# A two-layer graph network kernel on one core: the stretch ahead of its first gather is re-ordered

## The chip, the core and the metric

One core of one Trainium2 chip runs the whole kernel. The metric is device time in microseconds (us) of one launch; a kernel's time is the median of its runs. The names used below: PE is TensorE, DVE VectorE, ACT ScalarE, POOL GpSimd and SP SyncE, which here only issues DMAs.

## What is computed

The reference takes 3125 nodes with 128 features and 103125 edges, sorted by destination. Layer 0 is graph attention with 8 heads of 16 channels, layer 1 a relational layer with 32 edge types built from 8 bases:

```python
h = maximum(_layernorm(x), 0.0)
# layer 0: W projects h, every node gets 8 source and 8 destination scores
a_src = einsum('nhc,hc->nh', h @ W, att_src);  a_dst = einsum('nhc,hc->nh', h @ W, att_dst)
e = leaky_relu(a_src[src] + a_dst[dst], 0.2)
x = x + segment_sum((h @ W)[src] * softmax_by_dst(e)) + bias0
h = maximum(_layernorm(x), 0.0)
# layer 1: sum over edges by (type, node), then one matrix per type
agg = segment_sum(h[src] * norm, etype * n_nodes + dst)
x = x + relu(einsum('rnd,rdf->nf', agg, W_rel) + h_bias + h @ loop_weight)
```

## The kernel before, in words

Nodes are padded to 3200, that is 25 blocks of 128 (one node per partition) or 5 chunks of 5 blocks (NC = 5, CB = 5, CW = 640). The engines' programs are written out by hand, one function per engine, and meet at semaphores; within an engine the order is the written one.

There are three stretches.

- **The start**, up to the first gather. SP loads the nodes into `xs` (L517), then edge sources, destinations, types and weights (L519 to L526), then constants (L528 to L532); ACT's own queue loads `w_sb` and `att_c` (L723 to L725). POOL makes index tables and masks (L627 to L651) and zeroes 11904 columns of `big` with one memset (L652). DVE takes the layer norm's statistics of a block (L975, L980), and from ACT's square root (L692) the scales `rinv` and `nmr` (L986, L988). It copies the weights into `proj` (L1005, L1007, and after PE's small product L1564 also L1009 to L1011); PE's first transposes wait for the last of these copies (L1565). Then every chunk of nodes goes round four engines: ACT normalises it (L699), PE transposes it (L1557), ACT copies the result to SBUF (L706), PE projects it (L1572) and takes the scores (L1576), ACT copies the projection away (L713, L715), DVE copies the scores and reduces them to an extreme (L1048 to L1054). PE may write the scores of a chunk only when DVE has copied those of the chunk before, since they share one bank (L1574). Apart from that DVE checks the edges (L1018 to L1042): places of destinations within a window, steps from edge to edge, and their largest and smallest values. All the checks end in one flag (L1060 to L1091). With the flag, ACT takes exponentials of the scores (L736, L737), DVE scales the projected rows by them (L1099), and SP stores the rows in five pieces as `table0` (L536).
- **Layer 0's gathers**, 550 indirect DMAs of 128 rows each, issued one by one by POOL (L666). They wait for all of `table0` (L680). DVE, PE and ACT work on their results and on the dense part beside them.
- **Layer 1's gathers**, 706 more (L675), from `table1`, which layer 0 has written.

In the start of the kernel before, the nodes come in two transfers (one chunk, then four), so there are two semaphores, `s_x` and `s_xr`. The statistics of chunks 1 to 4 are taken in one go ahead of one set of scales for 20 blocks (L1013 to L1016), then follow all edge checks, and only then the loop over chunks that takes scores. ACT's and DVE's and PE's loops over chunks are hardware loops over pairs (`pairs`, L473).

Of the kernel before, what the change touches and what calls it, by code (L numbers as in the profile page):

```python
# [5 lines left out]
P = 128  # L6
N, E, D, H, C, R, B = 3125, 103125, 128, 8, 16, 32, 8
TILE = 128
# [4 lines left out]
TT = T  # L13
NI = (NG - 1) // SL
G_LAST = -(-E // TILE) - (NG - 1) * G
W0, S0 = 32, 4
# [3 lines left out]
CB = 5  # L20
# [127 lines left out]
def build(nc, x, src_t, dst_t, dst_r, src_r, typ_r, typ_t, wgt_t, w_att, att_src, att_dst, bias0, basis,  # L148
# [5 lines left out]
    with ctx:  # L154
# [3 lines left out]
        def sem(name):  # L158
            return ctx.enter_context(nc.semaphore(name))
# [173 lines left out]
        s_x = sem("s_x")  # L333
        s_xr = sem("s_xr")
# [138 lines left out]
        def pairs(eng, step):  # L473

            with eng.Fori(0, NC // 2) as i:
                step(i * 2, 0)
                step(i * 2 + 1, 1)
            step(NC - 1, 0)

        def last_chunk(c):  # L480
            return isinstance(c, int) and c == NC - 1
# [29 lines left out]
        EDGE_DMAS = 7  # L511
# [3 lines left out]
        def _(sp):  # L515
            for lo, hi, arrived in ((0, CB, s_x), (CB, NB, s_xr)):
                sp.dma_start(xs[:, lo * D:hi * D].rearrange("p (b f) -> p b f", b=hi - lo),  # L517
                             x[lo * P:hi * P, :].rearrange("(b p) f -> p b f", p=P)).then_inc(arrived, 16)
            sp.dma_start(src_i[:], src_t).then_inc(s_src, 16)  # L519
            sp.dma_start(dst_i, dst_t).then_inc(s_edges, 16)  # L520
            sp.dma_start(basei, dst_t[0, :].partition_broadcast(P)).then_inc(s_edges, 16)
            sp.dma_start(first[:], dst_t[0:1, :]).then_inc(s_edges, 16)
            sp.dma_start(dst_next[0:P - 1, :], dst_t[1:P, 0:XT]).then_inc(s_edges, 16)
            sp.dma_start(dst_next[P - 1:P, :], dst_t[0:1, 1:XT + 1]).then_inc(s_edges, 16)
# [101 lines left out]
        def _(pool):  # L626
# [25 lines left out]
            nc.gpsimd.memset(big[:, 0:HWAT], 0.0).then_inc(s_gset, 1)  # L652
            pool.wait_ge(s_gset, 15)
# [35 lines left out]
        def _(act):  # L689
            def root(variances, blk):  # L690
                act.wait_ge(s_var, variances)
                nc.scalar.activation(rstd[:, blk], mv[:, blk, 1], ACT.Sqrt, bias=eps_t[:],  # L692
                                     scale=1.0).then_inc(s_sqrt, 1)

            def normalise(nth, c, s, col):

                act.wait_ge(s_nmr, nth + 1)
                for k in range(CB):
                    last = nc.scalar.activation(hc[:, s, k * D:k * D + D], xs[:, at(c * CW + k * D, D)], ACT.Relu,  # L699
                                                bias=nmr[:, at(col + k, 1)], scale=rinv[:, at(col + k, 1)])  # L700
                last.then_inc(s_hc, 1)

            def features(c):

                act.wait_ge(s_hcp, c + 1)
                nc.scalar.copy(hcT, bank(0, CW)).then_inc(s_hcT, 1)  # L706

            def prepare(c, s):
                if not last_chunk(c):
                    normalise(1, c + 1, 1 - s, (c + 1) * CB)  # L710
                act.wait_ge(s_prj, c + 1)
                rows = ps[:, 1024:1024 + CB * 256].rearrange("p (b f) -> p b f", b=CB)
# [3 lines left out]
                if not last_chunk(c):  # L716
                    features(c + 1)
# [93 lines left out]
            def normalise_b(p, ordered):  # L811

                act.wait_ge(s_nmr, p + 3)
# [119 lines left out]
            with act.If(general < 1):  # L933
                root(IN_LOOP + NC + 1, slice(0, 2))
                act.wait_ge(s_nmr, IN_LOOP + 3)
# [32 lines left out]
        def _(dve):  # L968
# [28 lines left out]
            dve.wait_ge(s_x, 16)  # L997
            statistics(0, 0, CB, 0)
            scales(0, slice(0, CB))
# [7 lines left out]
            nc.vector.tensor_copy(wT, bank(0, P)).then_inc(s_vset, 1)  # L1007
            dve.wait_ge(s_pset, 2)
# [10 lines left out]
            for place, shared in ((loc0, S0), (loc1, S1)):  # L1019
                nc.vector.tensor_tensor(  # L1020
                    out=place.rearrange("p (k j) -> p k j", j=shared),
                    in0=dst_i.rearrange("p (k j) -> p k j", j=shared),
                    in1=basei.rearrange("p (k j) -> p k j", j=shared)[:, :, 0:1].to_broadcast([P, TT // shared, shared]),
                    op=ALU.subtract).then_inc(s_loc, 1)

            nc.vector.tensor_tensor(out=follow[:, 0, :], in0=dst_next, in1=dst_i[:, 0:XT],
                                    op=ALU.subtract).then_inc(s_loc, 1)
            nc.vector.scalar_tensor_tensor(out=follow[:, 1, :], in0=dst_i[:, 1:XT + 1], scalar=-1.0,
                                           in1=dst_i[:, 0:XT], op0=ALU.add, op1=ALU.subtract).then_inc(s_loc, 1)
            dve.wait_ge(s_gset, 10)  # L1030
            nc.vector.tensor_tensor(out=ahead, in0=first[0:1, BLOCK_TILE:BLOCK_TILE + AHEAD], in1=behind,
                                    op=ALU.subtract).then_inc(s_loc, 1)
            dve.wait_ge(s_loc, 5)
            for part, (rows, lo, hi) in enumerate(((P, 0, E // TILE), (E % TILE, E // TILE, E // TILE + 1))):
                for extreme, op in ((high, ALU.max), (low, ALU.min)):
                    nc.vector.tensor_reduce(out=extreme[0:rows, part, :], in_=loc[0:rows, :, lo:hi], axis=AX.X,
                                            op=op).then_inc(s_vset, 1)
            nc.vector.tensor_reduce(out=dense[:, 0:1], in_=loc0[:, 0:XT], axis=AX.X, op=ALU.max).then_inc(s_vset, 1)
            nc.vector.tensor_reduce(out=dense[:, 1:2], in_=follow.rearrange("p a t -> p (a t)"), axis=AX.X,
                                    op=ALU.min).then_inc(s_vset, 1)  # L1040
            nc.vector.tensor_reduce(out=least[:, 0:1], in_=ahead, axis=AX.X, op=ALU.min).then_inc(s_vset, 1)
            nc.vector.tensor_reduce(out=least[:, 1:2], in_=first[0:1, 0:XT], axis=AX.X, op=ALU.max).then_inc(s_vset, 1)  # L1042

            def prepare(c, s):
                dve.wait_ge(s_sc, c + 1)
                scores = bank(5, CW)
                chunk = at(c * CW, CW)
                nc.vector.tensor_copy(dscT[:, chunk], scores[0:H])  # L1048
                nc.vector.tensor_copy(sscT[:, chunk], scores[32:32 + H]).then_inc(s_scc, 1)
                dve.wait_ge(s_scc, c + 2)  # L1050
                dve.nop(nofuse=True)
                nc.vector.tensor_reduce(out=smc[:, 0, at(c, 1)], in_=sscT[:, chunk], axis=AX.X,
                                        op=ALU.max).then_inc(s_smc, 1)
                nc.vector.tensor_reduce(out=smc[:, 1, at(c, 1)], in_=sscT[:, chunk], axis=AX.X,  # L1054
                                        op=ALU.min).then_inc(s_smc, 1)

            pairs(dve, prepare)
# [39 lines left out]
            for c in range(NC):  # L1097
                blk = slice(c * CB, c * CB + CB)
                nc.vector.tensor_tensor(out=hw4[:, blk, :, 0:C], in0=hw4[:, blk, :, 0:C],  # L1099
                                        in1=hw4[:, blk, :, C:HF].to_broadcast([P, CB, H, C]),  # L1100
                                        op=ALU.mult).then_inc(s_row0, 1)
            nc.vector.tensor_copy(iota[:], iota_i[:]).then_inc(s_v2, 1)
# [12 lines left out]
            dve.wait_ge(s_gset, 16)  # L1115
# [97 lines left out]
            def late_outputs():  # L1213
# [26 lines left out]
                scales(IN_LOOP + 2, slice(0, 2))  # L1240

            def scales_b(p):
                dve.wait_ge(s_hc, p + NC)
                scales(p + 2, slice(0, 1))
# [303 lines left out]
        def _(pe):  # L1548
# [30 lines left out]
            pairs(pe, prepare)  # L1579
# [283 lines left out]
```

## Time and profile before

| what | value |
|---|---|
| median of 3 runs | 1680.53 us (1680.49 to 1683.48) |
| profiled execution, its own time | 1678.9 us |
| its span, first to last instruction | 1677.2 us |
| busy PE / DVE / ACT / POOL | 1314.4 / 1331.4 / 683.2 / 1208.4 us |
| chain that ended last: POOL, issue | 48%, 17% of the span |
| first gather starts | 67.31 us |

Busy shares are averages over three stretches with different limits. The chain of work that ended last is followed backwards from the last instruction; "issue" is time in which an engine waited for nothing that the profile shows. The timeline gives each instruction's start and duration; in square brackets stands how long the engine idled ahead of it and what released it.

### The profile page before, as it was taken

To read this page: it belongs to the slowest core of one execution; us is meant where nothing else is said; L and a number is where in the kernel's file an instruction comes from. 1 tells how busy PE (TensorE), PEld (TensorE's weight loads), DVE (VectorE), ACT (ScalarE), POOL (GpSimd) and SP (SyncE) were. 2 spreads that over 40 slices of the span, in tenths; PEclk is the share of its full clock that TensorE was granted. 3 is DMA by queue.
4 is the path that set the end of the run, shared out by engine and by line. 5 is a ranking of instruction groups with operands and counts; after the bars stand their busy time and mean duration, and the time that the engine had idled before them with its cause. 6 is when DMAs were issued, how large, how long until landed. Compare 5 with 4: busy or idle time off the path is not lost.

```text
span 1677.2 us, 28114 instructions
## 1 busy us (share of the span) xinstructions
PE 1314.4 (78%) x8020; PEld 777.2 (46%) x8020; DVE 1331.4 (79%) x2700; ACT 683.2 (41%) x1723; POOL 1208.4 (72%) x1276
## 2 busy tenths in 40 slices
PE   4277788887898998653888888888888888787886
PEld 2123233322233332332666656666666666565665
DVE  7668788877799999544999887888878877888784
ACT  3467778877722222344333223332323322333221
POOL 3377777777777777774777777777777777777774
PEclk9677799989999999755999998999999999999999
DMA  3333333333333333332332233222333223333231
GB/s 111 73 74 74 73 78 76 77 73 77 73 78 77 79 78 79 78 75 50 83 81 75 74 82 83 76 74 73 83 82 78 73 73 79 86 77 74 74 79 46
DMA packets 144215, 128.17 MB, mean 76 GB/s; under 512 B 54323, under 2 KB 122675, under 8 KB 144052
## 3 DMA queue, kind: packets, MB, share of 16 engines
q0 software_dynamic: 40192, 86.90, 21.9%
q1 hardware_dynamic: 103428, 39.31, 9.0%
q8 instruction: 68, 1.11, 0.3%
q14 instruction: 95, 0.78, 0.2%
q10 hardware_dynamic: 432, 0.07, 0.0%
HBM read 120.92 MB, written 5.22 MB: 75 GB/s over the span
## 4 chain that ended last, share of the span: by engine, by line
POOL 48%; issue 17%; DVE 4%; PE 2%; DMA 1%; DVEq 0%; ACT 0%; POOLq 0%; SPq 0%
POOL work L675 40%; POOL work L666 9%; DVE big L1173 2%; PE ps L1654 1%; DVE work L1130 1%; DMA work<-table,src_i 0%; PE ps L1791 0%; DVEq L1137 0%; PE ps L1613 0%; DVE keep L1119 0%; DVE big L1144 0%; DVE ps L1127 0%; PE ps L1602 0%; DMA out<-work 0%; PE ps L1620 0%
## 5 line engine op out<-in xcount | busy, mean ns | idle before, releaser
L675 POOL DMA_INDIRECT work<-table,src_i x706 | 669.9, 949 | 232.7 <-issue 215.0
L666 POOL DMA_INDIRECT work<-table,src_i x550 | 523.6, 952 | 212.7 <-issue 166.3
L1778 PE MATMUL ps<-keep,work 128*128 128x384 bf16 x2525 | 461.0, 330 | 47.9 <-DVE work L1404 47.8
L1778 PEld LDWEIGHTS ps<-keep,work 128*128 128x128 bf16 x2525 | 246.6, 102 | 205.8 <-DVE work L1404 67.9
L1654 PE MATMUL ps<-big 128*17 128x512 f32 x800 | 292.3, 619 | 32.1 <-DVE big L1173 32.0
L1791 PE MATMUL ps<-work 128*128 128x128 f32 x1616 | 223.5, 297 | 99.1 <-DMA work<-table,src_i 95.4
L1173 DVE SCALAR_TENSOR_TENSOR big<-ps,big 128x512 f32<-128x512 f32 x400 | 270.8, 741 | 0.1
L1791 PEld LDWEIGHTS ps<-work 128*128 128x128 f32 x1616 | 210.8, 209 | 124.1 <-issue 100.3
L1404 DVE TENSOR_TENSOR work<-selfs,ps 128x640 bf16<-128x640 int16 x250 | 197.9, 815 | 17.9 <-PE ps L1778 17.4
L1425 DVE TENSOR_TENSOR big<-big,ps 128x128 f32 x404 | 116.2, 288 | 113.6 <-PE ps L1791 73.1
L1404 DVE TENSOR_TENSOR work<-zl,ps 128x640 bf16<-128x640 int16 x255 | 199.0, 814 | 4.3 <-PE ps L1778 3.6
L922 ACT ACTIVATE ohT<-typ_f,row_f 128x128 f32<-128x128 int32 x202 | 70.0, 394 | 318.6 <-PE ps L1766 307.1
L913 ACT ACTIVATE selfs<-dstb,node_f 128x128 int16<-128x128 int32 x250 | 78.5, 389 | 211.4 <-DMA dstb<-src_r 175.2
L1389 DVE TENSOR_TENSOR work<-oh,ps 128x1024 f32<-128x1024 f32 x101 | 122.7, 1214 | 0.3 <-issue 0.3
L1654 PEld LDWEIGHTS ps<-big 128*17 128x17 f32 x800 | 44.8, 97 | 161.2 <-DVE big L1173 100.7
L913 ACT ACTIVATE zl<-dstb,node_f 128x128 int16<-128x128 int32 x255 | 79.7, 388 | 53.8 <-DVE work L1404 53.8
L1633 PE MATMUL ps<-big 128*128 128x500 bf16 x256 | 85.7, 476 | 16.5 <-issue 10.9
L1130 DVE TENSOR_TENSOR work<-work,ps 128x1088 f32<-128x1088 f32 x69 | 88.8, 1287 | 2.5
L1602 PE MATMUL ps<-w_sb,ohT 128*128 128x32 f32 x276 | 46.6, 294 | 52.6 <-ACT ohT L764 26.8
L1613 PE MATMUL ps<-work,keep 128*32 128x136 f32 x1104 | 77.2, 305 | 9.2 <-DVE big L1144 6.9
L776 ACT ACTIVATE big<-big,zl 128x128 bf16<-128x128 int16 x256 | 81.3, 388 | 4.6 <-PE ps L1633 2.3
L760 ACT ACTIVATE ohT<-dstb,big 128x128 f32<-128x128 int32 x138 | 47.8, 394 | 82.0 <-DMA w_sb<-vtab 62.5
(189 smaller groups left out, 1367.0 us busy)
## 6 DMA issues: line engine op xcount, KB each, us to landing
work<-table,src_i POOLq DMA_INDIRECT x1256
typ_f<-typ_r SPq DMA_DIRECT2D x202, 64.0 KB
dstb<-dst_r SPq DMA_DIRECT2D x138, 64.0 KB
w_sb<-vtab SPq DMA_DIRECT2D x552, 1.0 KB
dstb<-src_r SPq DMA_DIRECT2D x101, 64.0 KB
table<-big SPq DMA_DIRECT2D x5, 360.0 KB, 3.8
out<-work SPq DMA_DIRECT2D x25, 64.0 KB
table<-keep SPq DMA_DIRECT2D x23, 64.0 KB
```

The costliest lines, as they stand in the source:

```text
L666: nc.gpsimd.indirect_dma_start(out=g0[:, gi % SL, t, :], out_offset=None, in_=table0, in_offset=bass.IndirectOffsetOnAxis(ap=src_i[:, tile ...
L675: nc.gpsimd.indirect_dma_start(out=g1[:, s, t, :], out_offset=None, in_=table1, in_offset=bass.IndirectOffsetOnAxis(ap=src_i[:, gi * G + t ...
L913: last = nc.scalar.activation(srcx[s % 2][:, c, :], srcb[:, s % 2, :], ACT.Identity, scale=-1.0, bias=node_f[:, c * CB:c * CB + 1])
L1130: nc.vector.tensor_tensor(out=msg[:, s % 2].rearrange("p t (h c) -> p t h c", h=H), in0=g0[:, s, :, 0:ROWF].rearrange("p t (h c) -> p t h ...
L1173: nc.vector.scalar_tensor_tensor(out=ring[:, k % RING, :], in0=bank(2 + n % SPREADS, DW), scalar=hw[:, b, ROWF + h:ROWF + h + 1], in1=cnt[ ...
L1389: nc.vector.tensor_tensor(out=sel1[:, s], in0=oh1[:].unsqueeze(2).to_broadcast([P, G, B, W1]), in1=bank(5, G * B).rearrange("p (t b) -> p ...
L1404: nc.vector.tensor_tensor(out=ohx[:, c % OHS], in0=srcx[s % 2][:, c, :].unsqueeze(1).to_broadcast([P, CB, P]), in1=block_p, op=ALU.is_equa ...
L1425: nc.vector.tensor_tensor(out=table, in0=table, in1=bank(2 + s % 2, B * W1, k * B * W1).rearrange("p (b w) -> p b w", b=B), op=ALU.add).th ...
L1633: last = mm(cols(count_bank(g) * 512, CN), lo1h[:, g % LOS, j, :], rhs[:, g % 2, j, :], start=(j == 0), stop=(j == S0 - 1))
L1654: mm(ps[32 * q:32 * q + HF, 6 * 512:6 * 512 + DW], hw[:, b, h * HF:h * HF + HF], ring[:, k % RING, :], start=(b == 0), stop=(b == NB - 1)) ...
L1778: last = mm(cols((6 + s % 2) * 512, 3 * D), ohx[:, c % OHS, j, :], split[:, b].rearrange("p k c -> p (k c)"), start=(b == 0), stop=(b == N ...
L1791: last = mm(cols((2 + s % 2) * 512 + t // S1 * B * W1, B * W1), g1[:, s, t, :], sel1[:, s % 2, t].rearrange("p b w -> p (b w)"), start=(t ...
```

## The change

What it does, part by part:

1. The nodes come in five transfers, one for each chunk, with a semaphore each (`s_x[c]`). The five loads that hold destinations come next and have a semaphore of their own (`s_dst`); sources, types and weights follow.
2. POOL zeroes `big` with ten memsets of 1190 or 1191 columns.
3. DVE takes statistics and scales chunk by chunk. The statistics of chunk 1 stand ahead of the three small copies into `proj`. The edge checks are cut into `places`, `steps`, `extremes` (largest, then smallest) and `other_extremes`, and stand between the scores of the chunks.
4. ACT takes the square root of each chunk by itself, between the chunks, and after the last chunk computes one exponential of a constant, whose result nobody reads.
5. The loops over chunks of DVE, ACT and PE are written out.
6. The wait for types and weights on DVE moves behind the scaling of the rows (L1136 of the changed kernel). Counts that semaphores are compared with are adapted.

```diff
-            for lo, hi, arrived in ((0, CB, s_x), (CB, NB, s_xr)):
-                sp.dma_start(xs[:, lo * D:hi * D].rearrange("p (b f) -> p b f", b=hi - lo),
-                             x[lo * P:hi * P, :].rearrange("(b p) f -> p b f", p=P)).then_inc(arrived, 16)
+            for c in range(NC):
+                sp.dma_start(xs[:, c * CW:c * CW + CW].rearrange("p (b f) -> p b f", b=CB),
+                             x[c * CW:c * CW + CW, :].rearrange("(b p) f -> p b f", p=P)).then_inc(s_x[c], 16)
+            sp.dma_start(dst_i, dst_t).then_inc(s_dst, 16)
...
+            sp.dma_start(dst_next[P - 1:P, :], dst_t[0:1, 1:XT + 1]).then_inc(s_dst, 16)
             sp.dma_start(src_i[:], src_t).then_inc(s_src, 16)
...
-            nc.gpsimd.memset(big[:, 0:HWAT], 0.0).then_inc(s_gset, 1)
-            pool.wait_ge(s_gset, 15)
+            for k in range(ZEROED):
+                nc.gpsimd.memset(big[:, k * HWAT // ZEROED:(k + 1) * HWAT // ZEROED], 0.0).then_inc(s_gset, 1)
+            pool.wait_ge(s_gset, 14 + ZEROED)
...
             def prepare(c, s):
-                if not last_chunk(c):
-                    normalise(1, c + 1, 1 - s, (c + 1) * CB)
+                if c + 1 < NC:
+                    normalise(c + 1, c + 1, 1 - s, (c + 1) * CB)
+                if c + 2 < NC:
+                    root(c + 3, slice(c * CB + 2 * CB, c * CB + 3 * CB))
                 act.wait_ge(s_prj, c + 1)
...
             normalise(0, 0, 0, 0)
+            root(2, slice(CB, 2 * CB))
             features(0)
-            root(NC, slice(CB, NB))
-            pairs(act, prepare)
+            chunks(prepare)
+            nc.scalar.activation(mark[:, 6:7], eps_t[:], ACT.Exp)
...
             nc.vector.tensor_copy(wT, bank(0, P)).then_inc(s_vset, 1)
+            chunk_statistics(1)
             dve.wait_ge(s_pset, 2)
             nc.vector.tensor_copy(wcat[:, D:PW], bank(1, 2 * H)).then_inc(s_vset, 1)
             nc.vector.tensor_copy(w_sc[:, 0:H], bank(1, H, H)).then_inc(s_vset, 1)
             nc.vector.tensor_copy(w_sc[:, 32:32 + H], bank(1, H)).then_inc(s_vset, 1)
-
-            dve.wait_ge(s_xr, 16)
-            for c in range(1, NC):
-                statistics(c, c * CB, CB, c * CB)
-            scales(1, slice(CB, NB))
-
-            dve.wait_ge(s_edges, 16 * EDGE_DMAS)
...
+            chunk_scales(1)
+            chunk_statistics(2)
+            chunk_statistics(3)
+            chunk_scales(2)
+            places()
+            chunk_scores(0)
+            chunk_scales(3)
+            chunk_statistics(4)
+            chunk_scores(1)
+            chunk_scales(4)
+            steps()
+            chunk_scores(2)
+            extremes(high, ALU.max)
+            chunk_scores(3)
+            extremes(low, ALU.min)
+            chunk_scores(4)
+            other_extremes()
```

The bodies of the new DVE functions are the lines of the kernel before: `chunk_statistics` and `chunk_scales` call `statistics` and `scales` for five blocks, `chunk_scores` is DVE's old `prepare`, and the four checks hold the same instructions as L1018 to L1042.

How it moves instructions, at two places. The first is DVE after the copies of the weights, where the statistics of a chunk are L975 and L980 before and L977 and L982 after the change (`proj` holds the weights, `mv` means and variances, `rinv` and `nmr` the scales). Before:

```order
L1005 COPY proj<-w_sb 128x128
L1007 COPY proj<-ps 128x128 [waits s_pset]
L1009 COPY proj<-ps 128x16 [waits s_pset]
L1010 COPY proj<-ps 128x8
L1011 COPY proj<-ps 128x8
L975 BN_STATS stats<-xs 128x6 [waits s_xr,s_var]
```

Of the change:

```order
L1067 COPY proj<-w_sb 128x128
L1069 COPY proj<-ps 128x128 [waits s_pset]
L977 BN_STATS stats<-xs 128x6 [waits s_x1,s_var]
L977 BN_STATS stats<-xs 128x6 x4
L982 BN_AGGR mv<-stats 128x2 [waits s_bn]
L982 BN_AGGR mv<-stats 128x2 x4
L1072 COPY proj<-ps 128x16 [waits s_pset]
L1073 COPY proj<-ps 128x8
L1074 COPY proj<-ps 128x8
L988 RECIPROCAL rinv<-rstd 128x5 [waits s_sqrt]
L990 SCALAR_TENSOR_TENSOR nmr<-mv,rinv 128x5 [waits s_inv]
```

One chunk's statistics have moved ahead of the last three copies, and scales of five blocks follow them at once. The second place is DVE around the first scores: L1012 (L1020 before) is `places`, L1051 to L1057 (L1048 to L1054 before) are one chunk's scores.

```order
L988 RECIPROCAL rinv<-rstd 128x5 [waits s_sqrt]
L990 SCALAR_TENSOR_TENSOR nmr<-mv,rinv 128x5 [waits s_inv]
L1012 TENSOR_TENSOR keep<-big 128x808 [waits s_dst]
L1012 TENSOR_TENSOR keep<-big 128x808
L1051 COPY keep<-ps 8x640 [waits s_sc]
L1052 COPY hl<-ps 8x640
L1055 TENSOR_REDUCE smc<-hl 8x1 [waits s_scc]
L1057 TENSOR_REDUCE smc<-hl 8x1
L988 RECIPROCAL rinv<-rstd 128x5 [waits s_sqrt]
```

Before, eleven more instructions on edges (L1026 to L1042) stood between the second L1020 and the first L1048; they now stand behind later chunks' scores. The third place is ACT behind the last chunk. Before:

```order
L713 COPY big<-ps 128x5x8x16 [waits s_prj]
L715 COPY zl<-ps 128x80
L736 ACT_TABLE_LOAD [waits s_vset]
L736 ACTIVATE big<-selfs,fast 128x25x8 [waits s_sv]
L737 ACTIVATE big<-selfs,fast 128x25x8
```

Of the change:

```order
L714 COPY big<-ps 128x5x8x16 [waits s_prj]
L716 COPY zl<-ps 128x80
L734 ACT_TABLE_LOAD
L734 ACTIVATE mark<-eps_t 128x1
L738 ACTIVATE big<-selfs,fast 128x25x8 [waits s_vset,s_sv]
```

The table load no longer stands behind a wait on DVE's checks.

## Rows read from the trace of the kernel before

**Rows 1.** The page, costliest groups: the two lines of gathers.

```profile
L675 POOL DMA_INDIRECT work<-table,src_i x706 | 669.9, 949 | 232.7 <-issue 215.0
L666 POOL DMA_INDIRECT work<-table,src_i x550 | 523.6, 952 | 212.7 <-issue 166.3
```

**Rows 2.** POOL's waits from 66 us on: total us, times, longest.

```profile
POOL work L675 <- issue: 215.0, 705, 0.3
POOL work L666 <- issue: 166.3, 545, 0.3
POOL work L666 <- DMA table<-big: 45.2, 1, 45.2
POOL work L675 <- DMA table<-keep: 17.7, 1, 17.7
POOL work L666 <- DVE work L1130: 1.2, 4, 0.3
```

**Rows 3.** Timeline, end of the start: start us, duration us, instruction, [idle before <-releaser].

```profile
55.61 0.14 DVE L1089 TENSOR_SCALAR fast<-flag_f 128x1 f32<-128x1 f32 x1
...
55.84 1.28 ACT L736 ACT_TABLE_LOAD   x1 [6.21 <-DVE fast L1089]
57.13 0.63 ACT L736 ACTIVATE big<-selfs,fast 128x200 f32<-128x200 f32 x1
...
57.79 3.77 DVE L1099 TENSOR_TENSOR big<-big 128x640 f32<-128x640 f32 x5 [1.72 <-ACT big L736]
58.71 4.25 SPq L536 DMA_DIRECT2D table<-big  x5
...
67.31 1.36 POOL L666 DMA_INDIRECT work<-table,src_i  x1 [45.20 <-DMA table<-big]
```

**Rows 4.** Timeline, the first 16 us: POOL's memset and DVE's weight copies.

```profile
4.88 10.01 POOL L652 MEMSET big<- 128x11904 f32 x1
...
6.95 0.24 DVE L1003 TENSOR_TENSOR proj<-head_of,att_c 128x8 f32<-128x8 f32 x2
...
7.11 7.86 DVE L1005 COPY proj<-w_sb 128x128 f32<-128x128 f32 x1
7.25 7.72 DVE L1007 COPY proj<-ps 128x128 f32<-128x128 f32 x1
...
15.70 0.17 DVE L1009 COPY proj<-ps 128x16 f32<-128x16 f32 x1 [0.73 <-PE ps L1564]
```

**Rows 5.** Timeline, PE's work on chunk 0.

```profile
16.24 1.33 PE L1557 MATMUL ps<-ident,work 128*128 128x128 f32 x5 [0.59 <-DVE proj L1011]
...
21.05 2.36 PE L1576 MATMUL ps<-work,proj 128*40 128x512 f32 x4
```

**Rows 6.** Timeline, DVE from the edge checks to the first scores.

```profile
25.66 0.42 DVE L1026 TENSOR_TENSOR work<-work,big 128x256 f32<-128x256 int32 x1
...
27.29 1.83 DVE L1036 TENSOR_REDUCE high<-keep 128x2 f32<-128x1610 f32 x1
...
30.90 0.40 DVE L1038 TENSOR_REDUCE dense<-keep 128x1 f32<-128x256 f32 x1
...
32.99 0.80 DVE L1048 COPY keep<-ps 8x640 f32 x1
```

**Rows 7.** Timeline, DVE's last scores and what follows.

```profile
50.01 0.81 DVE L1048 COPY keep<-ps 8x640 f32<-8x640 f32 x1 [0.70 <-PE ps L1576]
...
53.33 0.15 DVE L1060 TENSOR_REDUCE smax<-smc 8x1 f32<-8x5 f32 x1
```

**Rows 8.** DMA share by windows: us from:to, length, busy by engine, clock, share, GB/s.

```profile
4.00:6.00 2.00, 0.48 (x1) 0.18 (x1) 1.23 (x7) 0.00 (x0) 2.00 (x3) 1.00 0.86 245
6.00:8.00 2.00, 0.00 (x0) 0.00 (x0) 1.60 (x11) 1.23 (x4) 2.00 (x1) 1.00 1.01 300
```

**Rows 9.** The same projection's matmuls in two stretches: 17 to 34, then 38 to 51 us.

```profile
L1572 PE MATMUL ps<-proj,work 128*128 128x144 f32 x20 | 5.5, 463 | 1.6 <-ACT work L706 1.6
L1572 PE MATMUL ps<-proj,work 128*128 128x144 f32 x30 | 4.5, 296 | 2.3 <-ACT work L706 2.3
```

**Rows 10.** Windows of the gathers' first stretches; same columns as rows 8.

```profile
110.00:200.00 90.00, 62.72 (x342) 28.55 (x341) 74.18 (x200) 70.50 (x186) 68.33 (x72) 0.74 0.33 75
...
400.00:500.00 100.00, 87.84 (x467) 31.07 (x467) 82.95 (x161) 54.09 (x114) 75.87 (x80) 0.97 0.33 76
```

More of the change, by code:

```diff
@@ L332, in build @@
         s_edges = sem("s_edges")
-        s_x = sem("s_x")
-        s_xr = sem("s_xr")
+        s_x = [sem(f"s_x{c}") for c in range(NC)]
+        s_dst = sem("s_dst")
         s_src = sem("s_src")
@@ L471, in hl_at, with chunks @@
             return 5 * 512 if p < NB - 1 else 7 * 512
[L473 to L481, printed above, removed]
+        def chunks(step):
+            for c in range(NC):
+                step(c, c % 2)
         def groups(step, block_part=None):
@@ L715, in prepare @@
                 nc.scalar.copy(zl[:, at(c * CB, CB), :], rows[:, :, D:PW]).then_inc(s_prjc, 1)
-                if not last_chunk(c):
+                if c + 1 < NC:
                     features(c + 1)
@@ L996, in _, with chunk_statistics, chunk_scales, places @@
             nc.vector.memset(low[:], 0.0).then_inc(s_vset, 1)
-            dve.wait_ge(s_x, 16)
-            statistics(0, 0, CB, 0)
-            scales(0, slice(0, CB))
+            def chunk_statistics(c):
+                dve.wait_ge(s_x[c], 16)
+                statistics(c, c * CB, CB, c * CB)
+            def chunk_scales(c):
+                scales(c, slice(c * CB, c * CB + CB))
+            def places():
+                dve.wait_ge(s_dst, 16 * DST_DMAS)
+                for place, shared in ((loc0, S0), (loc1, S1)):
+                    nc.vector.tensor_tensor(
+                        out=place.rearrange("p (k j) -> p k j", j=shared),
+                        in0=dst_i.rearrange("p (k j) -> p k j", j=shared),
+                        in1=basei.rearrange("p (k j) -> p k j", j=shared)[:, :, 0:1].to_broadcast(
+                            [P, TT // shared, shared]),
+                        op=ALU.subtract).then_inc(s_loc, 1)
@@ new lines, in steps @@
+            def steps():
+                nc.vector.tensor_tensor(out=follow[:, 0, :], in0=dst_next, in1=dst_i[:, 0:XT],
+                                        op=ALU.subtract).then_inc(s_loc, 1)
+                nc.vector.scalar_tensor_tensor(out=follow[:, 1, :], in0=dst_i[:, 1:XT + 1], scalar=-1.0,
+                                               in1=dst_i[:, 0:XT], op0=ALU.add, op1=ALU.subtract).then_inc(s_loc, 1)
+                dve.wait_ge(s_gset, 10)
+                nc.vector.tensor_tensor(out=ahead, in0=first[0:1, BLOCK_TILE:BLOCK_TILE + AHEAD], in1=behind,
+                                        op=ALU.subtract).then_inc(s_loc, 1)
@@ new lines, in extremes, with other_extremes @@
+            def extremes(extreme, op):
+                dve.wait_ge(s_loc, 5)
+                for part, (rows, lo, hi) in enumerate(((P, 0, E // TILE), (E % TILE, E // TILE, E // TILE + 1))):
+                    nc.vector.tensor_reduce(out=extreme[0:rows, part, :], in_=loc[0:rows, :, lo:hi], axis=AX.X,
+                                            op=op).then_inc(s_vset, 1)
+            def other_extremes():
+                nc.vector.tensor_reduce(out=dense[:, 0:1], in_=loc0[:, 0:XT], axis=AX.X, op=ALU.max).then_inc(s_vset, 1)
+                nc.vector.tensor_reduce(out=dense[:, 1:2], in_=follow.rearrange("p a t -> p (a t)"), axis=AX.X,
+                                        op=ALU.min).then_inc(s_vset, 1)
+                nc.vector.tensor_reduce(out=least[:, 0:1], in_=ahead, axis=AX.X, op=ALU.min).then_inc(s_vset, 1)
+                nc.vector.tensor_reduce(out=least[:, 1:2], in_=first[0:1, 0:XT], axis=AX.X,
+                                        op=ALU.max).then_inc(s_vset, 1)
@@ new lines, in chunk_scores @@
+            def chunk_scores(c):
+                dve.wait_ge(s_sc, c + 1)
+                scores = bank(5, CW)
+                chunk = slice(c * CW, c * CW + CW)
+                nc.vector.tensor_copy(dscT[:, chunk], scores[0:H])
+                nc.vector.tensor_copy(sscT[:, chunk], scores[32:32 + H]).then_inc(s_scc, 1)
+                dve.wait_ge(s_scc, c + 2)
+                dve.nop(nofuse=True)
+                nc.vector.tensor_reduce(out=smc[:, 0, c:c + 1], in_=sscT[:, chunk], axis=AX.X,
+                                        op=ALU.max).then_inc(s_smc, 1)
+                nc.vector.tensor_reduce(out=smc[:, 1, c:c + 1], in_=sscT[:, chunk], axis=AX.X,
+                                        op=ALU.min).then_inc(s_smc, 1)
@@ L1026, in _ @@
[L1026 to L1055, printed above, removed]
@@ L1577, in prepare @@
                 last.then_inc(s_sc, 1)
-            pairs(pe, prepare)
+            chunks(prepare)
             pe.wait_ge(s_vset, 31)
```

33 lines of the change are left out of this document (15 added, 18 removed).

## The prediction

> **What bounds the kernel now.** I read the page's costliest groups first. 1256 gathers stand at the top [rows 1], each 0.95 us long and followed by 0.30 us of issue (166.3 / 545 in rows 2). POOL's waits then show that this pace is hardly ever broken: from the first gather to the end POOL waits 17.7 us once for `table1` and 1.2 us in four pieces for DVE, and nothing else [rows 2]. So the end lies a fixed distance behind the first gather: 1677.2 - 67.3 = 1609.9 us of span. PE and DVE are each busy for over 1300 us, but that costs nothing as long as POOL does not wait for them. What the change can win or lose is the start of the first gather, 67.31 us, and I followed that back in the timeline.
>
> The first gather waits for the table's stores; these for DVE's scaling L1099; that for ACT's L736; that for a table load of 1.28 us, which starts when DVE's last check is done [rows 3]. Those checks follow the last chunk's scores [rows 7]. Scores of chunk 0 were ready on PE at 23.4 [rows 5], but DVE took them up at 32.99, since all edge checks stood ahead [rows 6]. And chunk 0 itself began late: PE's first transposes at 16.24 [rows 5] waited for small copies on DVE, which stood behind L1005, a copy of 128 columns that took 7.86 us [rows 4]. It ended at 14.97, 0.08 us after POOL's memset of 10.01 us. L1003 and the earlier reciprocals ran beside the same memset unharmed, so the memset holds up some DVE instructions and not all.
>
> **The change part by part.**
>
> *Memset in ten pieces.* A piece is 10.01 / 10 = 1.0 us plus some start-up, so I take a pitch of 1.05. From 4.88 the pieces end at 5.9, 7.0 and 8.0. L1067 (the old L1005) comes up at 7.11 in the third piece, runs at 8.05 and is done near 8.15 instead of 14.97; the copy behind it ends by 8.3. The trace has no DVE copy facing several POOL instructions back to back, so the gain has two bounds: 6.8 us if DVE gets in at the first end of a piece, 0 if only behind the last (near 15.6). I take the first, since the only row there is shows the copy served at the first end of an instruction that came. The ten start-ups cost POOL half a microsecond, and POOL has nothing to do until 21.25, when it converts the types: nothing.
> The Trainium skill, SBUF — State Buffer, section "Who interferes with whom", says that a copy in such a mode and a GpSimd instruction shut each other out for a whole instruction, whoever is first; by that too one piece is the price.
>
> *Statistics of chunk 1 moved ahead of the three small copies.* Against me: one chunk's statistics take 1.7 us (L975 starts 15.93, 17.64, 19.36). From 8.3 they end at 10.0, the copies at 10.25, PE starts on chunk 0 at 10.4. That is 5.8 earlier than 16.24; without this move it would be 7.2 earlier.
>
> *PE on chunk 0.* Same instructions, 16.24 to 23.41 = 7.2 us [rows 5]. Scores ready at 17.6.
>
> *DVE until then.* Scales of chunk 1 (0.5 with the square root), statistics of chunks 2 and 3 (3.4) to 14.2; scales of chunk 2 wait for ACT, which normalises chunk 1 from 12.4 for 2.03 us and then takes the root, to 15.2; `places` 1.83 (23.83 to 25.66) to 17.0. All inside PE's 7.2 us: nothing. If that cover went, each microsecond would count in full.
>
> *DVE from the first scores on.* Now DVE sets the end: five chunks' scores at 3.3 us (50.01 to 53.33, rows 7) = 16.5; statistics of chunk 4, 1.7; two sets of scales 0.7, and a wait of 0.6 to 1.1 for ACT's root, which stands behind a chunk's normalising, say 0.9; `steps` 27.29 - 25.66 = 1.6; `extremes` 30.90 - 27.29 = 3.6; `other_extremes` 32.99 - 30.90 = 2.1 [rows 6]. Sum 27.1, with 0.3 for gaps 27.4. It ends at 45.0 instead of 53.33: 8.3 us won. Within it the checks fill gaps in which DVE would wait for PE; PE's round needs 4.2 us a chunk at its later speed, DVE's 5.2 to 6, so PE is ahead. Only `other_extremes` stands behind the last scores.
>
> *Table load.* It starts when ACT is through with its last copies, hidden under DVE's last scores and checks. L738 can start 0.1 after the last check as the load does now: 57.13 - 55.84 = 1.29 us won [rows 3]. By the Trainium skill, ScalarE: Activation LUTs, section "What ACT_TABLE_LOAD costs", a switch costs a drain of about 1.38 us beside its 1.28 us. By that the sum would be 1.4 us larger; here the load starts 0.09 us after the check's end and the exponential follows at once, so the rows speak for 1.29.
>
> *Five transfers for two, destinations ahead of sources.* The old second transfer landed by about 11. Chunk 1 is wanted at 8.3, chunk 2 at 10.7, 3 at 12.4, 4 near 21. At 245 and 300 GB/s [rows 8] four microseconds bring 1.1 MB, more than three chunks of 0.33 MB, so in order the first four chunks are in by 8 to 9. Bounds: nothing, and for a chunk's landing as slow as the first's 3.8 us each, one behind the other, up to 3.6 (chunk 3 at 16.0 for 12.4), of which some is under PE's cover. I take nothing. SP issues as many descriptors as before, and sources, now later, are first used by the gather.
>
> *Loops written out, counts.* The score round costs 3.37 in the loop and 3.3 outside; it is in the figure above.
>
> **Sum.** 8.3 + 1.3 = 9.6 us: the first gather at 57.7, the profiled execution 1678.9 - 9.6 = 1669.3. The median of the runs lies 1.6 above that execution, which gives 1680.5 - 9.6 = **1670.9**.
>
> **The rivals.**
>
> *A: POOL keeps the way shut over all pieces.* L1067 then ends near 15.6, statistics of chunk 1 make it 17.4, PE starts at 17.7, scores are ready at 24.9, and 27.4 later it is 52.3: 1.0 won, with the load 2.3. Time 1678.2, no change. For it: the pieces are queued with no wait between them. Against it: the row quoted above.
>
> *B: PE stays slow and takes the bound.* A projection matmul takes 463 ns until 34 us and 296 ns after 38 [rows 9]; the clock column reads 1.00 in both and does not tell them apart, the duration does. It turned while PE was without a gap from 34.7 to 38.1. If it never turned, five rounds of 7.2 from 10.4 end at 46.4, with scores 3.3 and checks 2.1 at 51.8: 1.5 won, with the load 2.8, time 1677.7. Against it: PE now has such work without a gap already from 12.5 to about 18.9.
>
> *C: transfers or ACT later than thought.* The price is the 3.6 above or a second root's wait of 1; time 1671.5 to 1674.5.
> The Trainium skill, DMA: Bandwidth & Descriptors, section "Rules for kernel authors", asks for few transfers of 1 MiB or more; by it cutting the nodes in five is wrong, and this is where it would show.
>
> *D: slower.* While layer 0 is gathered PE is busy 0.88 of 400 to 500 at a mean clock of 0.97, and at 0.74 from 110 to 200 [rows 10]; the four short waits for DVE [rows 2] say that POOL has little slack there. The clock's falls there may come at other moments once the start is moved. If its mean between 200 and 550 fell below 0.97 x 0.88 = 0.85, PE would be full and each further 0.01 would cost about 350 x 0.012 = 4 us. It decides from about 0.82, where the 9.6 won are eaten and 3.4 more (a loss that can be told) with them: 1684 to 1690. Against it: nothing in that work changes.
>
> **How the numbers follow.** Measurements of this kernel tell about 0.2% or 3.4 us from no change, so faster means below 1677.2 and slower above 1683.9. My forecast 0.66, with a range of its own of 1668 to 1673 (root's wait, gaps, the piece's pitch and what a run differs); C 0.13; A 0.11 and B 0.04, both within 0.2%, plus 0.01 for like mishaps; D 0.05. Faster 0.79, same 0.16, slower 0.05. The range runs from 1667.5 to 1678.5, so that it takes in A and B and leaves out D and the tails.
>
> **What the profile of the changed kernel would show.** The copy L1067 under 1.2 us long and over by 8.5; PE's first transposes near 10.4; first scores L1051 near 17.6; the first L1094 near 45; L738 within 0.2 of the last check, and a table load well ahead of it; the first gather near 57.7, and POOL's waits after it still 17 to 19 us. Wrong it would be if L1067 ended with the tenth piece (A), if L1607 stayed at 463 ns past 25 us (B), if DVE idled for `xs` (C), or if POOL waited for L1130's successor for more than a few microseconds (D).

## The result, and the profile after

| | before | changed | ratio, 95% interval |
|---|---|---|---|
| median of 14 runs each | 1680.6 us | 1675.75 us | 0.9966 (0.9957 to 0.9975) |
| profiled execution, its own time | 1678.9 us | 1675.93 us | |
| its span | 1677.2 us | 1674.2 us | |
| first gather starts | 67.31 us | 63.23 us | |

The change makes the kernel faster by 0.34% (0.25 to 0.43), some 5.7 us by the ratio; 1670.9 had been forecast, 9.6 us less than before. The runs of either kernel spread over 5 to 7 us, so the steps are read from the profiles, by the start of the first gather. That came 4.1 us earlier, not 9.6.

The timeline of the changed kernel at its start, to be held against [rows 4, 5] (start us, duration us, instruction, [idle before <-releaser]):

```profile
4.87 10.36 POOL L651 MEMSET big<- 128x1190 f32 x10
...
7.00 8.32 DVE L1067 COPY proj<-w_sb 128x128 f32<-128x128 f32 x1
7.13 8.18 DVE L1069 COPY proj<-ps 128x128 f32<-128x128 f32 x1
7.33 7.99 DVE L977 BATCH_NORM_STATS2 stats<-xs 128x6 f32<-128x128 f32 x5
...
15.49 0.45 DVE L982 BATCH_NORM_AGGREGATE mv<-stats 128x2 f32<-128x6 f32 x5 [0.17 <-DVE stats L977]
...
16.41 1.33 PE L1592 MATMUL ps<-ident,work 128*128 128x128 f32 x5 [0.41 <-DVE proj L1074]
```

The copy of the weights is held as before: it ends at 15.32, 0.09 us after the tenth piece (4.87 + 10.36). No piece let it in. The five statistics of chunk 1, which stand behind it, end at that same moment, so the hold covered their 1.06 us, and PE starts at 16.41, where it started at 16.24.

The first scores and the end of the start, to be held against [rows 3, 6, 7]:

```profile
21.30 1.90 DVE L1012 TENSOR_TENSOR keep<-big 128x808 f32<-128x808 int32 x2
...
23.12 0.81 DVE L1051 COPY keep<-ps 8x640 f32<-8x640 f32 x1
...
48.98 0.13 DVE L1094 TENSOR_REDUCE smax<-smc 8x1 f32<-8x5 f32 x1
...
51.65 0.14 DVE L1123 TENSOR_SCALAR fast<-flag_f 128x1 f32<-128x1 f32 x1
...
51.89 0.63 ACT L738 ACTIVATE big<-selfs,fast 128x200 f32<-128x200 f32 x1 [10.11 <-DVE fast L1123]
...
52.55 3.77 DVE L1133 TENSOR_TENSOR big<-big 128x640 f32<-128x640 f32 x5 [0.44 <-ACT big L738]
53.46 4.91 SPq L534 DMA_DIRECT2D table<-big  x5
...
63.23 1.37 POOL L665 DMA_INDIRECT work<-table,src_i  x1 [41.87 <-DMA table<-big]
```

DVE takes the first scores 9.9 us earlier and is done with all of them and the checks at 48.98, 4.35 us earlier: PE's part began no earlier, but DVE no longer idles. ACT's exponential starts 0.24 us behind the start of the last check, where it was 1.52 [rows 3]. So the scaling ends 5.24 us earlier. Then 1.16 us of it are lost again: 6.91 us lie between its end (56.32) and the first gather, where 5.75 did.

4.35 and 1.28 make 5.63, not 5.24. The missing 0.39 us lie in the making of the flag, for which PE adds up the checks in two small products. Before:

```profile
54.41 0.38 PE L1581 MATMUL ps<-diag_s,ones 8*128 8x8 f32 x2 [4.44 <-DVE bad L1078]
54.73 0.43 PE L1582 MATMUL ps<-bad,ones 128*128 128x13 f32 x2
```

Changed:

```profile
50.06 0.59 PE L1616 MATMUL ps<-diag_s,ones 8*128 8x8 f32 x2 [8.52 <-DVE bad L1112]
50.59 0.60 PE L1617 MATMUL ps<-bad,ones 128*128 128x13 f32 x2
```

The granted clock over these products is 0.50 (50.0 to 51.3 us), the lower level of 1.2 GHz, where it was 0.84 (54.4 to 55.2), and from their start to their end they take 1.13 us for 0.75. PE stood idle for 8.52 us ahead of them and not 4.44, since `other_extremes` now stands behind the last scores; but that the longer pause is the reason is not shown, for in run 6 the pause is 4.44 us again and the clock over them still 0.53 (53.6 to 54.8). So 4.35 + 1.28 - 0.39 - 1.16 gives the 4.1 us.

POOL's waits behind that, against [rows 2]:

```profile
POOL work L674 <- issue: 214.6, 704, 0.3
POOL work L665 <- issue: 167.1, 548, 0.3
POOL work L665 <- DMA table<-big: 41.9, 1, 41.9
POOL work L674 <- DMA table<-keep: 17.7, 1, 17.7
POOL work L665 <- DVE work L1165: 0.3, 1, 0.3
```

The gathers run at their pace and the one long wait is still 17.7 us.

### The profile page after: what moved, and what is told of

Read it like the earlier page. It is cut to its first block, busy times and chain, and to the rows that moved or that the text cites. A ratio compares the mean times of both kernels' runs of the same rounds, so it can differ in the third digit from the quotient of the medians.

```text
span 1674.2 us, 28041 instructions
## 1 busy us (share of the span) xinstructions
PE 1315.7 (79%) x8020; PEld 779.2 (47%) x8020; DVE 1330.2 (79%) x2706; ACT 684.1 (41%) x1727; POOL 1209.3 (72%) x1285
## 3 DMA queue, kind: packets, MB, share of 16 engines
q8 instruction: 68, 1.11, 0.3%
## 4 chain that ended last, share of the span: by engine, by line
POOL 44%; issue 19%; PE 14%; DVE 11%; ACT 8%; SPq 2%; DMA 1%; DVEq 1%; POOLq 0%; ACTq 0%
POOL work L674 35%; POOL work L665 8%; PE ps L1689 6%; ACT big L778 3%; DVE big L1208 2%; ACT big L787 2%; PE ps L1668 2%; PE ps L1813 2%; DVE work L1439 1%; ACT big L782 1%; DVE work L1165 1%; SPq L554 1%; PE ps L1655 1%; DVE big L1460 1%; PE ps L1637 1%
## 5 line engine op out<-in xcount | busy, mean ns | idle before, releaser
L1439 DVE TENSOR_TENSOR work<-selfs,ps 128x640 bf16<-128x640 int16 x250 | 197.8, 814 | 18.5 <-PE ps L1813 16.3
L915 ACT ACTIVATE zl<-dstb,node_f 128x128 int16<-128x128 int32 x255 | 79.7, 388 | 54.4 <-DVE work L1439 53.8
L1179 DVE TENSOR_TENSOR big<-big,ps 128x64 f32 x138 | 30.3, 219 | 66.5 <-PE ps L1656 44.5
```

The lines of the kernel that those rows point to most:

```text
L915: last = nc.scalar.activation(srcx[s % 2][:, c, :], srcb[:, s % 2, :], ACT.Identity, scale=-1.0, bias=node_f[:, c * CB:c * CB + 1])
L1439: nc.vector.tensor_tensor(out=ohx[:, c % OHS], in0=srcx[s % 2][:, c, :].unsqueeze(1).to_broadcast([P, CB, P]), in1=block_p, op=ALU.is_equa ...
```

## The experiments

All are told by four numbers: when the first copy of the weights ends, when DVE starts on the reduction behind all scores and checks ("checks' end", L1094 and its like), how long the stores take (end of the scaling to the first gather), and the first gather. Ratios are to the kernel before, run on the same chip.

| kernel | copy ends | checks' end | stores | first gather | ratio (interval) |
|---|---|---|---|---|---|
| before | 14.97 | 53.33 | 5.75 | 67.31 | |
| changed | 15.32 | 48.98 | 6.91 | 63.23 | 0.9966 (0.9957 to 0.9975) |
| 1 one memset | 14.95 | 49.89 | 6.65 | 63.87 | 0.9961 (0.9947 to 0.9975) |
| 2 pieces waited for | 7.28 | 45.35 | 6.95 | 59.63 | 0.9940 (0.9926 to 0.9954) |
| 3 memset behind copies | 7.16 | 44.83 | 6.43 | 58.58 | 0.9935 (0.9920 to 0.9949) |
| 4 same, in the kernel before | 7.20 | 51.88 | 5.78 | 65.98 | 0.9978 (0.9965 to 0.9991) |
| 5 no early table load | 15.33 | 49.38 | 5.75 | 63.74 | 0.9973 (0.9961 to 0.9985) |
| 6 checks first | 15.32 | 52.54 | 6.25 | 66.11 | 0.9981 (0.9972 to 0.9990) |
| 7 = 3, places later | 7.32 | 42.32 | 6.77 | 56.41 | 0.9928 (0.9914 to 0.9942) |
| 8 = 3, two transfers | 7.31 | 46.20 | 6.51 | 60.04 | 0.9948 (0.9935 to 0.9962) |
| 9 PE's flag later | 15.31 | 50.27 | 7.24 | 64.84 | one run |
| 10 three flags later | 15.31 | 49.77 | 7.25 | 64.36 | 0.9972 (0.9961 to 0.9982) |
| 11 = 7, three flags later | 7.19 | 42.63 | 7.51 | 57.48 | 0.9941 (0.9927 to 0.9954) |
| 12 = 7, PE's flag behind the stores | 7.17 | 43.39 | 5.80 | 56.52 | 0.9926 (0.9912 to 0.9940) |

**1. One memset.** The changed kernel with `ZEROED = 1`.

> The changed kernel with POOL's zeroing in one memset again. Theory Q (POOL instructions that follow each other without a wait keep DVE's copy out until the last of them ends): the ten pieces gain nothing and cost their start-ups, so the copy of the weights ends 0.3 to 0.4 us earlier than in the changed kernel (14.9 to 15.0 against 15.32), the first gather starts within 0.5 us of 63.2, and the time is the changed kernel's within 1 us. Rival P (each piece's end lets DVE in, and the copy was held by something else in the changed kernel): one memset is no better or worse at the copy by more than 1 us either way.

The copy ends at 14.95. Ten pieces or one are the same to DVE, 0.37 us apart. The first gather is at 63.87, 0.2 us further from 63.2 than theory Q allowed: DVE's checks ended 0.9 us later although PE began 0.36 earlier. In this execution PE's matmuls turned to their shorter durations later (the scores of chunk 0 took 2.35 us for 1.57).

**2. The pieces with a wait between them.**

```diff
             for k in range(ZEROED):
+                pool.wait_ge(s_gset, 14 + k)
                 nc.gpsimd.memset(big[:, k * HWAT // ZEROED:(k + 1) * HWAT // ZEROED], 0.0).then_inc(s_gset, 1)
```

> The changed kernel, with POOL waiting for each piece to be complete before it starts the next. Theory Q: a wait between the pieces opens the way, so the copy of the weights ends with the third piece, near 8.2 to 8.5 us, PE starts on chunk 0 between 10 and 11 (5.5 to 6.5 earlier), and the first gather starts 3 to 6 us earlier than 63.2. Rival P or any other cause of the hold (the arrival of the weights, say): the copy still ends at 15 or later and the first gather stays within 0.7 us.

Its timeline:

```profile
6.91 0.37 DVE L1068 COPY proj<-w_sb 128x128 f32<-128x128 f32 x1
...
4.97 11.43 POOL L652 MEMSET big<- 128x1190 f32 x10
...
9.11 1.33 PE L1593 MATMUL ps<-ident,work 128*128 128x128 f32 x5 [1.11 <-DVE proj L1075]
```

The same ten memsets, each now complete before the next begins, and the copy takes 0.37 us for 8.32. It even ends ahead of what was expected. The price is 1.07 us on POOL (11.43 for 10.36), which has time. So what kept DVE out was not the length of an instruction but an unbroken run of them: theory Q holds and its rival falls. PE starts at 9.1, 7.3 us earlier, more than the 5.5 to 6.5 expected, and the first gather 3.6 us.

The Trainium skill, SBUF — State Buffer, section "Who interferes with whom", has the first to issue keep the shared pair for the whole instruction. Run 1 agrees, with one memset of 10.01 us. In the changed kernel DVE was kept out for ten instructions of 1.08 us in a row, though, and there the measurement decides.

**3 and 4. Zeroing behind the copies**, in the changed kernel and in the kernel before.

```diff
+            pool.wait_ge(s_vset, 9)
             for k in range(ZEROED):
```

> The changed kernel, with all of POOL's zeroing behind the two copies of the weights (POOL waits for the second). Theory Q: the copy of the weights takes 0.1 to 0.2 us and ends near 7.2; PE starts on chunk 0 near 9 to 10; DVE is busy without long waits from then, so its checks' end moves from 49.0 to 42 to 45 and the first gather from 63.2 to 56 to 59.5; time 4 to 7 us under the changed kernel's. If something else held the copy, nothing moves but POOL's memset.

> The kernel before, with only the one memset behind the two copies of the weights. The copies end near 7.4 and PE starts on chunk 0 near 9, but all edge checks still stand ahead of the first scores and wait for the last of the seven edge loads, which landed near 21.2. Theory: DVE's first place subtraction starts near 21.5 instead of 23.8, so the first gather comes only 2 to 3 us earlier (64.5 to 65.5 against 67.3), and the time is 2 to 3 us under before. Rival (the hold was worth its full 7.8 us in the kernel before): the first gather near 60.

In 3 the copy takes 0.22 us and the first gather comes at 58.58, as expected. But PE's start moved by 7.3 us and the gather by 4.7 only. DVE shows why:

```profile
17.21 1.91 DVE L1013 TENSOR_TENSOR keep<-big 128x808 f32<-128x808 int32 x2 [3.49 <-DMA work<-dst_t]
```

The destinations land at 17.2, and with `places` ahead of the first scores DVE stands still for 3.49 us. In 4 the same repair is worth 1.3 us, less than the 2 to 3 expected. There everything on edges stands ahead of the scores, and its first instructions wait for the edge loads:

```profile
21.80 2.57 DVE L1021 TENSOR_TENSOR keep<-big 128x808 f32<-128x808 int32 x2 [2.15 <-DMA wgt<-wgt_t]
```

They start 2.03 us earlier than before the edit, but take 2.57 us for 1.90, while POOL converts the types beside them; that POOL is the cause is not shown. So at the first gather the hold cost 4.7 us in the changed kernel and 1.3 in the one before: the new order is what makes its removal pay. The times of the runs do not tell the two apart: 0.31% between run 3 and the changed kernel, 0.22% (0.09 to 0.35) between run 4 and the kernel before.

**5. Without the early table load.**

```diff
-            nc.scalar.activation(mark[:, 6:7], eps_t[:], ACT.Exp)
```

> The changed kernel without the exponential behind ACT's last copy, so that the table load stands again between DVE's last check and ACT's exponential of the scores. Theory: that exponential starts 1.45 us behind the start of DVE's last check instead of 0.24, and the first gather 1.2 to 1.3 us later than in the changed kernel, 64.4 to 64.6. Rival (what the load's early place wins at the scaling is lost again in the table's stores, which lay 1.0 us longer between the last scaling and the first gather in the changed kernel): stores are back at 5.8 us and the first gather comes at 63.2 to 63.7.

The rival was right (63.74, at the edge of its 63.2 to 63.7). Counted from the checks' end, the first gather comes after 14.36 us without the early load and after 14.25 with it. The 1.28 us are won at ACT and lost in the stores, which take 5.75 us again without it. The issues of the five stores tell where; here are the second of the changed kernel and the second of this run:

```profile
54.14 1.59 SPq L534 DMA_DIRECT2D table<-big  x1
```

```profile
55.81 0.38 SPq L534 DMA_DIRECT2D table<-big  x1
```

**6. All checks first.** The changed kernel with `steps`, `extremes` and `other_extremes` directly behind `places`, ahead of the first scores.

> The changed kernel with all edge checks ahead of the first scores, as in the kernel before; nodes' statistics stay chunk by chunk. Theory (DVE works without a pause from 16 us on, so what order it takes its work in matters only by the pauses that arise): the first scores are taken 5.5 to 7.5 us later, but DVE then waits for PE about 0.8 us a chunk, so the checks end 2 to 4 us later than 48.98 and the first gather starts at 65 to 67. Rival (whatever stands ahead of the first scores delays the end by its whole length): 6 us or more later, 69 or more.

The first scores are taken at 30.39, the checks end 3.56 us later and the first gather comes 2.88 us later (66.11). DVE's waits of this run, against no wait for scores in the changed kernel (engine, line, what ended it: us in total, times, longest):

```profile
DVE keep L1051 <- PE ps L1611: 3.6, 3, 1.8
```

That wait is the 3.56 us. What interleaving is worth here is the pauses it fills, not the length of what it moves.

**7. Places later**, on top of 3: the order is now statistics of chunk 4, scores of chunk 0, scales of chunk 3, `places`, scores of chunk 1.

> The run with the zeroing behind the weight copies, and the place subtractions moved behind the scores of chunk 0 and its successor's scales, with the statistics of chunk 4 ahead of those scores. Theory (with the hold gone, the arrival of the destinations near 17.2 us is what DVE waits for, 3.5 us): that wait vanishes, the checks' end moves from 44.8 to 41 to 42.5, the first gather from 58.6 to 55 to 56.5. Rival (PE's rounds, slow at first, bound instead): the checks' end stays above 43.5.

The wait for destinations is gone, the first scores are taken at 15.90, the checks end at 42.32 and the first gather starts at 56.41.

**8. Nodes in two transfers**, on top of 3.

> The run with the zeroing behind the weight copies, with the nodes in two transfers as in the kernel before (one chunk, then four). Theory: chunk 1's statistics, wanted at 7.3 us, wait for the whole second transfer, which lands near 10 to 11; PE's start on chunk 0 moves from 9.1 to 12 to 13 because the three small copies stand behind them. But DVE waited 3.5 us for the destinations further on, which swallows most of it: the first gather comes 0 to 1 us later than 58.6. Rival (five transfers are slower to land than two): PE's start on chunk 0 stays at 9 to 10.

```profile
DVE stats L978 <- DMA xs<-x_pad: 3.4, 1, 3.4
DVE keep L1013 <- DMA work<-dst_t: 1.2, 1, 1.2
```

With two transfers chunk 1's statistics wait 3.4 us and PE starts at 12.75 for 9.13; the wait for destinations shrinks from 3.5 to 1.2 and swallows some, and the gather is 1.5 us later, half a microsecond more than expected. In the changed kernel itself the five transfers should have nothing to give, since DVE is held until 15.3 and a second transfer would be in before that; no run tried it. The Trainium skill, DMA: Bandwidth & Descriptors, section "Rules for kernel authors", asks for 1 MiB or more per transfer for the most bandwidth. Here 320 KB each were no slower where it mattered: none of the five took more than 5.8 us to land (run 3), the large one of the two took 9.3 (run 8).

**9 to 12. Whose packet meets the stores.** In the changed kernel's trace one packet on each of two instruction queues moves at about 53.8 us, 2 us behind the flag and just ahead of the long issue. In the kernel before the flag is the same 2 us earlier, but the stores begin only after the table load, and the packet (57.8) comes before their data (from 59.6). The lines are the larger packet's (queue, packets, MB, share of the window), in 53.6 to 54.0 us of the changed kernel and in 57.6 to 58.0 us of the kernel before:

```profile
q8 instruction: 1, 0.02, 24.0%
```

```profile
q8 instruction: 1, 0.02, 21.1%
```

PE, ACT and POOL all read the flag and then branch past the code for other inputs. The edit, for PE in 9, for all three in 10 and 11:

```diff
+            pe.wait_ge(s_row0, NC)
             pe.wait_ge(s_flag, 1)
             general = pe.value_load(flag[0:1, 0:1], min_val=0, max_val=1)
```

> The changed kernel with PE reading the flag (a load, then branches) only when DVE has scaled all rows. In the changed kernel one transfer on each of two instruction queues moves about 2 us behind the flag, and the issue of the second table store, begun right behind it, takes 1.59 us against 0.38 in the kernel before. Theory F1 (PE's branch past the code for other inputs causes that transfer): the second store's issue is back under 0.5 us, and the first gather starts 5.7 to 6.0 us behind the end of DVE's scaling instead of 6.9, near 62.1. Rival F2 (another engine's branch, or the table load itself): the issue stays above 1 us and the first gather stays near 63.2.

> The same for PE, POOL and ACT together. Theory F (branches at the flag, of whichever engine, fetch instructions in the stores' way): second store's issue under 0.5 us, first gather 5.7 to 6.0 us behind the end of the scaling, near 62.1, and the time 1 us under the changed kernel's. Rival G (the early table load itself slows the stores, or stores that start earlier meet something at a fixed time): no change from 6.4 to 7.0 us.

> The run with zeroing behind the weight copies and the places later, with the three flag reads behind the scaling. Theory F: first gather near 55.2 to 55.6 instead of 56.4, time 12 us under the kernel before, a ratio near 0.993. Rival G: first gather at 56.2 to 56.7, ratio that of the run without the later reads.

In all three the second issue is back at 0.38 to 0.40 us, with PE's read alone already. So it is PE's reading of the flag, with the branch behind it, that brings the packet into the stores' way; the smaller packet stayed at 55.0 us in run 9. But no time was won: stores took 7.24 to 7.51 us. The time to landing of the five stores, kernel before, changed kernel and run 10:

```profile
DMA to landing us min/median/max: 2.7/3.8/4.6
```

```profile
DMA to landing us min/median/max: 4.0/4.5/5.1
```

```profile
DMA to landing us min/median/max: 2.7/3.8/6.1
```

The larger of the two packets has moved to 61.6 in run 9 and 61.2 in run 10 (54.3 in run 11), in among the last store's data, and that store now lands after 6.1 us (6.4 in run 11). The theory was right on the issue and wrong on the gather; in run 11 the gather came at 57.48, later than theory and rival had it. Hence the last run, with `pe.wait_ge(s_tab0, 16 * NC)` in that place, on top of 7:

> The run with zeroing behind the weight copies and the places later, with PE reading the flag only when all five stores have landed. Before this, an instruction packet that belongs to PE's branch met the stores: at their start it made the second issue 1.2 us longer, at their end (the runs with later flag reads) the last store landed after 6.1 to 6.4 us instead of 4.6. Theory (that packet is what the stores lose by, wherever it falls among them): issues of 0.4 us, the last store landing within 4.7 us, the first gather 5.7 to 6.0 us behind the end of the scaling, so near 55.4 instead of 56.4. Rival (the packet only marks something else, and stores that start this early take longer anyway): 6.4 us or more.

```profile
46.95 3.77 DVE L1134 TENSOR_TENSOR big<-big 128x640 f32<-128x640 f32 x5 [0.45 <-ACT big L739]
47.86 4.25 SPq L534 DMA_DIRECT2D table<-big  x5
56.52 1.32 POOL L666 DMA_INDIRECT work<-table,src_i  x1 [35.64 <-DMA table<-big]
```

```profile
DMA to landing us min/median/max: 2.7/3.9/4.7
```

The packet moves at 57.5, behind everything, and the stores take 5.80 us, though the smaller packet (48.2) is in among them: the larger one is what they lose by. The gather is nevertheless at 56.52 and not 55.4, because the checks ended 1.07 us later than in run 7: from there on it is 13.1 us for 14.1. PE's first scores took 2.36 us for 1.75 in this execution; PE had begun 0.15 us earlier and its matmuls turned to the shorter durations later in its program. So the stores' 1 us is shown by the stores' own time, and not by the kernel's. Run 7 and run 12 are the fastest kernels, at 0.9928 and 0.9926, which cannot be told apart; both beat the changed kernel clearly.

## Why the prediction held in its sign and range, and which step failed

The time was forecast at 1670.9 us and came out at 1675.75, outside the forecast's own 1668 to 1673. The stated range of 1667.5 to 1678.5 held only because it had been drawn wide enough to take in rival A, and A is what came, so that it held is in part luck.

- **What bounds** stood. In the profiles all of the gain is the first gather's. From there to the end it is 1609.9 us before and 1611.0 after; over all runs, between 1605 and 1612. The gathers themselves, 1256 of them, have a mean of 945 to 948 ns between 800 and 1650 us from run to run, which by an estimate (1256 x 3 ns) makes up some 4 us of that spread. So single executions do not tell 4.1 us at the gather from 4.85 between the medians or 5.7 by the ratio, and why the runs give rather more than the gather's 4.1 was not settled.
- **The memset in ten pieces** is the step that failed. 6.8 us were put on it, with 0 as the lower bound, and 0 it was (runs 1 and 2). The one row had shown a copy served at the end of the instruction that held it, but nothing was queued behind that instruction. I took "served at the end of an instruction" from it where it said as well "served when the other engine fell idle". A copy let in early would have been worth 4.7 us at the gather (run 3). This was rival A, to which I gave 0.11, and its price of 2.3 us was too low by 1.8: the checks end 3.3 us before A's 52.3, and 1.5 are lost again behind them, 0.39 at the flag and 1.16 in the stores.
- **Statistics of chunk 1 ahead of the copies** cost 0, not 1.7 us: behind a held copy they ran under its hold. PE's start is 1.3 us ahead of rival A's for that. The prediction's "7.2 earlier" without this move does not follow from its own figures either: 10.4 - 1.7 = 8.7 is 7.5 earlier than 16.24.
- **DVE from the first scores on** was 25.9 us, not 27.4: for ACT's roots DVE did not wait once in that stretch (0.9 had been put on it), and the 0.3 for gaps was not needed; five chunks' scores took 16.1 us for 16.5, `extremes` 3.8 for 3.6. PE's first round took 6.4 us for 7.2, since its matmuls turned to shorter durations within it.
- **The interleaving** was right as a mechanism: DVE's pauses, not the checks' length, count. Run 6 prices it at 2.9 us of the 4.1 at the gather.
- **The table load**: 1.29 us forecast, 1.28 won at ACT, 0.1 left at the gather (run 5). What I had called next on the path, the stores, I took as moving along unchanged. They moved into PE's instruction packet. The flag's products on PE were another term taken as unchanged; they cost 0.39 us. The Trainium skill's ScalarE: Activation LUTs, section "What ACT_TABLE_LOAD costs", would have added a drain of about 1.38 us to the gain; no row shows it, the gain at ACT was 1.28.
- **Transfers**: nothing, as forecast, though because the hold covers it, by the times of the trace. The destinations landed at 17.2 us (run 3) and not before 15.2 as `places` would have wanted them at in my sum; had the memset's step come true, 2 us would have been missing there (run 3 shows 3.5).
- **Rivals B and D** did not come. PE's projection matmuls ran at a mean of 460 ns until 21 us and of 296 ns from 23 us on, the turn falling into work without a gap from 18.5 on. POOL waited 0.3 us for DVE.

## What to carry to other kernels

Cutting a long GpSimd memset into pieces did not let VectorE's copy in; a semaphore wait between the pieces did, and so did putting it behind the work it would hold, which cost nothing here, where GpSimd had time. When work is moved off the critical path, ask what the next transfer now runs into: here 1.3 us were won ahead of the stores and given back in them. Look too at the clock of the small jobs on the path: PE did two here at the lower level, for 0.39 us. And interleaving on a busy engine is worth the pauses that it fills, so count the pauses, not the instructions moved.

## What the runs showed of the hardware that was not expected

- POOL kept a copy of DVE waiting over ten memsets of 1.08 us in a row, and for none when each waited for the one before (8.32 and 0.37 us).
- Statistics behind the held copy started in their turn, 7.33 us on, and all ended with it at 15.32: what stands behind a held instruction is not all lost time.
- PE's reading of the flag, with the branch behind it, is followed by a packet on an instruction queue: after 1.8 to 2.5 us where it reads at the flag, after some 4 us with the stores under way (runs 9 to 11), after some 1 us behind them (run 12). Met by stores it costs them 0.5 to 1.8 us, at their start by an issue of 1.0 to 1.6 us for 0.38, at their end by a landing of 6.1 to 6.4 us for 4.6.
- After 8.52 us without work PE did its two small products at a granted clock of 0.50, in 1.13 us (changed kernel). After 4.44 us without work it did them at 0.84 in 0.75 us in the kernel before, but at 0.53 in 1.11 us in run 6, so the length of the pause alone does not tell.
